# Group sums and log-sum rounding move from VectorE to GpSimd and ScalarE in a fused attention and MLP layer

### What does this kernel compute?

```python
attn = softmax(einsum('bhnd,bhmd->bhnm', q, k) * scale)
gw = softmax(einsum('bhnd,hmd->bhnm', q, gp) / t)        # 20 group weights a token
group_weight = einsum('bhnm,bhkm->bhnk', gw, gw)
attn = attn * group_weight
attn = attn / (attn.sum(axis=2, keepdims=True) + 1e-08)
out = einsum('bhnm,bhmd->bhnd', attn, v)
```

### What was edited?

For the second and third group GpSimd sums the 20 weights by five additions (20 to 10, 5, 2 and the odd one, 1, total), at the step after the exponential; VectorE takes the reciprocal one step later than before, and GpSimd's normalization too is one step later. The first group stays as it was, but for its place in the tables. ScalarE copies the transposed log sums from PSUM into `lse_all` at the head of its step, which frees the bank, and GpSimd, after its work for the step's product, makes `lse_hi` and `lse_lo` from that copy.

```diff
-GW_EXP, GW_SUM, GW_NORM = (1, 18, 62), (2, 19, 63), (3, 20, 64)
+GW_EXP, GW_ADD, GW_SUM, GW_NORM = (1, 18, 62), (None, 19, 63), (2, 20, 64), (3, 21, 65)
...
@@ load_lse (SyncE)
-                for r, part in enumerate((lse_hi, lse_lo)):
-                    if r == 0:
-                        sp.wait_ge(lse_hi_ok, hd + 1)
-                    else:
-                        wait_taken(sp, "lse", hd, 0)
+                for r, (part, done) in enumerate(((lse_hi, lse_hi_ok), (lse_lo, lse_lo_ok))):
+                    sp.wait_ge(done, hd + 1)
...
@@ GpSimd, in each step, after crec and vc
+                if s in GW_ADD:
+                    g, w = GW_ADD.index(s), gw[:, :, 0:GP_NUM]
+                    adds = ((g_halves, w[:, :, 0:10], w[:, :, 10:20]), (g_fifths, g_halves[:, :, 0:5], g_halves[:, :, 5:10]),
+                            (g_pairs, g_fifths[:, :, 0:2], g_fifths[:, :, 2:4]), (g_four, g_pairs[:, :, 0], g_pairs[:, :, 1]))
+                    pool.wait_ge(g_exp, g + 1)
+                    for n, (total, a, b) in enumerate(adds):
+                        if n > 0:
+                            pool.wait_ge(g_add, len(adds) * (g - 1) + n)
+                        pool.tensor_tensor(total, a, b, ALU.add).then_inc(g_add, 1)
+                    pool.wait_ge(g_add, len(adds) * g)
+                    pool.tensor_tensor(gsum[:, :], g_four, g_fifths[:, :, 4], ALU.add).then_inc(g_sum, 1)
...
@@ GpSimd, after x_part and the projections' additions, before the splits
+                for what, hd, _ in turns_at(s):
+                    if what == "lse":
+
+                        wait_taken(pool, "lse", hd, 0)
+                        if hd > 0:
+                            pool.wait_ge(lse_in[(hd - 1) % HG], 32 * ((hd - 1) // HG + 1))
+                        pool.tensor_copy(lse_hi[:, :], lse_all[:, :]).then_inc(lse_hi_ok, 1)
+                        pool.wait_ge(lse_hi_ok, hd + 1)
+                        pool.tensor_tensor(lse_lo[:, :], lse_all[:, :], lse_hi[:, :].bitcast(F32),
+                                           ALU.subtract).then_inc(lse_lo_ok, 1)
+                        pool.wait_ge(lse_lo_ok, hd + 1)
...
@@ ScalarE, side turns at the head of a step
+                elif what == "lse":
+                    if g > 0:
+
+                        act.wait_ge(lse_lo_ok, g)
+                    act.copy(lse_all[:, :], side_ps[0:TT, 0:P]).then_inc(done, 1)
...
@@ VectorE, side turns
-                elif what == "lse":
-                    wait_turn(dve, what, g, part)
-                    if g > 0:
-
-                        dve.wait_ge(lse_in[(g - 1) % HG], 32 * ((g - 1) // HG + 1))
-                    dve.tensor_copy(lse_hi[:, :], side_ps[0:TT, 0:P]).then_inc(lse_hi_ok, 1)
-                    dve.wait_ge(lse_hi_ok, g + 1)
-                    dve.tensor_tensor(lse_lo[:, :], side_ps[0:TT, 0:P], lse_hi[:, :].bitcast(F32),
-                                      ALU.subtract).then_inc(done, 1)
...
@@ VectorE, end of a step
                 if s in GW_SUM:
                     g = GW_SUM.index(s)
-                    dve.wait_ge(g_exp, g + 1)
-                    step(dve.tensor_reduce(gsum[:, :], gw[:, :, 0:GP_NUM], X, ALU.add))
+                    if g == 0:
+                        dve.wait_ge(g_exp, 1)
+                        step(dve.tensor_reduce(gsum[:, :], gw[:, :, 0:GP_NUM], X, ALU.add))
+                    else:
+                        dve.wait_ge(g_sum, g)
                     dve.reciprocal(grec[:, :], gsum[:, :]).then_inc(g_rec, 1)
```

More of the change, by code:

```diff
@@ L257, in metaformer_layer @@
         log_sum, neg_lse = sb("log_sum", [P, TILES]), sb("neg_lse", [P, TILES])
+        lse_all = sb("lse_all", [TT, P])
         lse_hi, lse_lo = sb("lse_hi", [TT, P], F32R), sb("lse_lo", [TT, P], F32R)
@@ L272, in metaformer_layer @@
         z4 = g_hi[:, :].rearrange("p (t r j) -> p t r j", r=P // KRON, j=KRON)
+        g_work = attn_t[:, GROUPS - 1, :]
+        g_halves = g_work[:, 0:10 * NT].rearrange("p (a m) -> p a m", a=NT)
+        g_fifths = g_work[:, 10 * NT:15 * NT].rearrange("p (a m) -> p a m", a=NT)
+        g_pairs = g_work[:, 15 * NT:17 * NT].rearrange("p (a m) -> p a m", a=NT)
+        g_four = g_work[:, 17 * NT:18 * NT]
         x_work = wqkv[:, 0, :, :, :].rearrange("p w k n -> p (w k n)")
@@ L305, in metaformer_layer @@
         g_stacked = [sem(f"g_stacked{h}") for h in range(G_SLOTS)]
-        g_exp, g_rec, g_ok = sem("g_exp"), sem("g_rec"), sem("g_ok")
-        s_mm, s_max, s_exp, s_log, lse_ok, lse_hi_ok = (
-            sem("s_mm"), sem("s_max"), sem("s_exp"), sem("s_log"), sem("lse_ok"), sem("lse_hi_ok"))
+        g_exp, g_add, g_sum, g_rec, g_ok = sem("g_exp"), sem("g_add"), sem("g_sum"), sem("g_rec"), sem("g_ok")
+        s_mm, s_max, s_exp, s_log, lse_ok, lse_hi_ok, lse_lo_ok = (
+            sem("s_mm"), sem("s_max"), sem("s_exp"), sem("s_log"), sem("lse_ok"), sem("lse_hi_ok"), sem("lse_lo_ok"))
         lse_in = [sem(f"lse_in{h}") for h in range(HG)]
@@ L648, in side @@
                 half = slice(part * CH, (part + 1) * CH)
-                if what in ("logit", "lse"):
+                if what == "logit":
                     return
```

### What does the profiler show before the change?

The page is one execution under the profiler, slowest core; times in us unless marked ns, Lnnn a source line. Parts: engine busy times, 40 slices in busy tenths (PEclk is TensorE's granted clock), DMA queues, the critical chain, the costliest instruction groups (busy, mean ns, idle before and its releaser), DMA issues.

```text
span 339.5 us, 6274 instructions; the slowest of 8 cores (334.9 to 339.5 us)
## 1 busy us (share of the span) xinstructions
PE 323.6 (95%) x2065; PEld 213.1 (63%) x2065; DVE 269.4 (79%) x510; ACT 255.6 (75%) x396; POOL 164.4 (48%) x376
## 2 busy tenths in 40 slices
PE   8999888998999999999999989999999999999895
PEld 7878677655756566667675755666566564554662
DVE  4527975698899999989889989899998996565932
ACT  2335995587889989888887889899999996551682
POOL 5480440445574585346665635845534545542400
PEclk9999997699999999999999999999999999999999
DMA  7799725006007334350230553048022040000022
GB/s 183 197 288 261 166 66 125 1 3 139 18 2 177 73 93 111 84 121 2 68 88 1 122 127 90 24 96 186 15 62 50 3 102 11 15 2 12 1 84 103
DMA packets 14290, 28.62 MB, mean 84 GB/s; under 512 B 4370, under 2 KB 9138, under 8 KB 14130
## 3 DMA queue, kind: packets, MB, share of 16 engines
q1 hardware_dynamic: 13250, 26.92, 32.1%
q10 hardware_dynamic: 1008, 1.30, 1.4%
HBM read 6.08 MB, written 1.57 MB: 23 GB/s over the span
## 4 chain that ended last, share of the span: by engine, by line
PE 74%; DVE 11%; issue 6%; ACT 5%; SPq 1%; POOL 1%; DMA 1%; DVEq 0%; POOLq 0%; ACTq 0%
PE ps L968 12%; PE ps L949 11%; PE ps L995 11%; PE ps L930 11%; DVE neg_s L1207 5%; PE ps L869 5%; DVE attn L1226 4%; PE ps L786 3%; PE ps L877 3%; ACT neg_s L709 2%; PE ps L795 2%; PE ps L1059 2%; PE ps L1071 2%; PE ps L1085 2%; PE ps L902 1%
## 5 line engine op out<-in xcount | busy, mean ns | idle before, releaser
L1226 DVE CUSTOM_DVE_ANT_0 attn<-ps,attn 128x1024 f32<-128x1024 f32 x96 | 117.2, 1220 | 31.6 <-PE ps L968 29.6
L709 ACT ACTIVATE neg_s<-neg_s,neg_max 128x1024 f32<-128x1024 f32 x96 | 110.5, 1152 | 28.3 <-DVE neg_s L1207 25.9
L1207 DVE TENSOR_SCALAR_CACHE_REDUCE neg_s<-ps 128x1024 f32<-128x1024 f32 x96 | 116.1, 1215 | 2.2 <-PE ps L930 2.2
L698 ACT ACTIVATE attn<-ps 128x1024 f32<-128x1024 f32 x96 | 97.6, 1016 | 13.2 <-PE ps L949 12.8
L564 POOL TENSOR_TENSOR crec<-csum,minus_one 128x1 f32<-128x1 f32 x96 | 52.6, 548 | 87.3 <-DVE csum L1226 87.0
L968 PE MATMUL ps<-gb_st,ga_st 96*128 96x512 f32 x192 | 71.7, 454 | 1.4 <-DMA gb_st<-g_hi 1.0
L930 PE MATMUL ps<-k_st,q_st 96*128 96x512 f32 x186 | 64.3, 427 | 4.6 <-DVE neg_s L1207 4.5
L949 PE MATMUL ps<-q_st,k_st 98*128 98x512 f32 x192 | 63.8, 414 | 1.9 <-DVE csum L1226 1.5
L995 PE MATMUL ps<-attn,vc 128*32 128x256 f32 x768 | 52.7, 390 | 0.4 <-POOL vc L573 0.4
L930 PEld LDWEIGHTS ps<-k_st,q_st 96*128 96x128 f32 x186 | 31.1, 191 | 24.9 <-DVE neg_s L1207 20.9
L949 PEld LDWEIGHTS ps<-q_st,k_st 98*128 98x128 f32 x192 | 34.4, 192 | 17.9 <-ACT attn L698 8.5
(11 more groups left out here) (118 smaller groups left out, 342.4 us busy)
## 6 DMA issues: line engine op xcount, KB each, us to landing
k_st<-k_hi SPq DMA_DIRECT2D x24, 128.0 KB, 2.4
q_st<-q_hi SPq DMA_DIRECT2D x24, 128.0 KB, 2.3
ga_st<-g_hi SPq DMA_DIRECT2D x24, 128.0 KB, 2.3
gb_st<-g_hi SPq DMA_DIRECT2D x24, 128.0 KB, 2.3
k_st<-k_lo SPq DMA_DIRECT2D x12, 128.0 KB, 2.4
q_st<-q_lo SPq DMA_DIRECT2D x12, 128.0 KB, 2.4
ga_st<-g_lo SPq DMA_DIRECT2D x12, 128.0 KB, 2.3
gb_st<-g_lo SPq DMA_DIRECT2D x12, 128.0 KB, 2.3
```

Source lines behind the costliest of these rows:

```text
L698: act.activation(attn[:, j % RING, :], wide(st_bank(j)), ACT.Exp).then_inc(st_exp, 1)
L709: act.activation(neg_s[:, s % COPIES, :], neg_s[:, s % COPIES, :], ACT.Exp, bias=neg_max[:, s:s + 1], scale=-1.0, accum_out=row_sum[:, s:s ...
L1207: dve.tensor_scalar(neg_s[:, s % COPIES, :], wide(s_bank(s)), -1.0, 3.4e38, ALU.mult, ALU.min, accum_out=neg_max[:, s:s + 1]).then_inc(s_m ...
L1226: dve.tensor_tensor_reduce(a, wide(gg_bank(j)), a, 1.0, 1e-8, ALU.mult, ALU.add, csum[:, j:j + 1]).then_inc(a_ok, 1)
```

### What were the times without the change?

| | |
|---|---|
| time, median of 3 runs | 338.79 us (338.3 to 339.05) |
| profiled execution: time; span of the slowest core | 341.35 us; 339.5 us (cores 334.9 to 339.5) |
| busy: TensorE matmul, VectorE, ScalarE, GpSimd | 95%, 79%, 75%, 48% of the span |
| chain that ended last | TensorE 74%, VectorE 11%, issue 6%, ScalarE 5% |
| VectorE's product (L1226) | 96 of 1220 ns; idle before it 31.6 us, of which 29.6 for TensorE's group product |
| DMA from issue to landing, stacks of q | 2.3 to 2.4 us |

### What was predicted before the run?

TensorE was taken to set most steps, with VectorE's operations counting only where longer than its wait. Terms summed to 2.7 us gained and 2.1 us lost: 338.2 us, 8 times in 10 between 336.0 and 340.8 us.

### What happened to the run time?

New time over old: 1.010, so slower.

| | before | changed |
|---|---|---|
| time, median of 6 runs beside each other | 338.92 us (338.3 to 340.51) | 341.54 us (340.95 to 345.33) |
| ratio to before, 95% interval | | 1.010 (1.006 to 1.014): slower |
| the same again, later | 338.45 us | 343.74 us; 1.0133 (1.0081 to 1.0185) |
| profiled execution: spans of the cores | 334.9 to 339.5 us | 336.2 to 339.9 us |
| busy: VectorE, GpSimd | 269.4, 164.4 us | 263.1, 176.5 us |

The medians are of all runs; the ratios leave out runs in which the cores of a die were disturbed. VectorE is busy 6.3 us less (on the slowest core of each profile), and the kernel takes about 1% longer. These are groups of instructions on GpSimd in the changed kernel (line, operation, count, busy us, mean ns). They stand for the earlier trace rows; the addition of the earlier trace rows takes what it took (574 ns).

A forecast was written before the change was run, and what follows sets the result against it.

The forecast's parts named there:

- the late log sums: At each head GpSimd rounds after the tile's product, so stores land about when TensorE loads weights; charged 0.1 us, 1.2 us in all.
- The way to the other side: Log sums 0.3 us late at eleven heads, TensorE can't make it up: 340.5 us; slower by over 0.2% given 0.35.
- The sums: Two of three group sums of 0.816 us leave VectorE, 1.6 us; 1.2 us gained, their steps having nothing to hide them.
- waiting for GpSimd: GpSimd's five additions, about 2.2 us, reach VectorE's reciprocal some 0.3 us late, twice.
- the later normalization: GpSimd's group normalization comes one step ahead of its transposes; charged 0.3 us.
- The log sums' gain: VectorE loses two operations at each of 12 heads, 6.6 us, mostly hidden; 0.1 to 0.15 us a head gained, 1.5 us.
- The store's landing: A head's second log-sum store takes some 2.3 us to land, the stacks' median; log sums arrive at 164.4 to 164.7 us.

### Why was the prediction wrong?

The forecast was 338.2 us, slightly faster; the kernel takes 341.54 us, 1.0% longer.

**The main cause** is the log sums of the last head. They are rounded by GpSimd behind its work for the step's product, where VectorE had rounded them ahead of it. In the last steps, which have no scores left, TensorE is ready for the tile that needs them before they have landed, as the second store is issued 2.7 us later than before: its weight load waits 1.83 us (core 5), and the products of tiles 87 and 88 start 3.26 us apart (median of the cores) where they started 1.63 us apart. With this one head moved in the kernel before, and nothing else, the kernel took 343.04 us, 1.0115 times as long (1.0076 to 1.0155), as large a loss as the whole change. With GpSimd's two operations put ahead of its wait for the product, or with the last head put back on VectorE, the distance was 1.63 us and no loss was left that clears the noise (1.0009, from 0.9971 to 1.0048, and 1.0005, from 0.9956 to 1.0053); cores at full clock, that is those whose granted clock averaged 0.998 or more, took 334.4 us in both (the kernel before 335.0 us beside them), where the changed kernel's took 336.1 us (the kernel before 334.8 us beside it).

**The step that failed**: the prediction charged the late log sums 0.1 us a head, 1.2 us in all, from one head in the middle of the loop. For that head the estimate held: they would arrive just when TensorE needs them, and in the changed kernel that load waits for nothing, while three other heads of that core wait 0.27 to 0.38 us. But twelve heads are not alike. In the middle of the loop TensorE needs the log sums 6.6 us after their transpose, at the last head, where the scores are gone, after 4.2 us, and GpSimd still takes them only behind the product, its inversion and its scaling. There the weight load waits 1.83 us and nothing behind it makes up for it. The way to the other side that the prediction named, log sums 0.3 us late at eleven heads, had the right operation and the wrong place.

The first head is the other exception. There ScalarE's copy and GpSimd hand the log sums to the queue 0.64 us later than VectorE did (1.25 for 0.61 us after the transpose), the stacks behind them land later, and TensorE's matmuls wait 0.70 to 0.80 us for these. With the log sums back on VectorE tiles 13 to 17 take 12.30 us, with the change 12.92 us. The kernel before takes 12.87 us in its one trace, since on most of its cores the queue spent up to 0.9 us more on issuing the second store; whether it does so in every run isn't known. The forecast had no term for stores that wait in the queue behind the log sums.

**The loss is larger than the late store.** Among cores at full clock the change costs 1.3 us against the kernel before (336.1 against 334.8 us in the same set of runs), and 2.5 us against the kernel in which the sums alone were moved (333.6 us, in another set): by the traces 1.6 us for the wait at the last head, 0.6 us at the first, and 0.4 us more over tiles 68 to 95, whose cause is open. But the time is that of the slowest of eight cores, and against the kernel before it went up by 1.0% in one set of runs and by 1.3% in the other, some 3.4 and 4.5 us. Part of that comes from the pause itself: in the kernels in which the last head waits, the granted clock fell at or right after the pause on 5 of 32 cores traced, which cost the one core of the changed kernel's first trace 1.6 us more; in the kernels without that wait it fell there on none of 32. The Trainium skill, "TensorE: Matmul & The Clock Gate", section "What's actually happening", says that the clock is set "based on how busy the PE has been recently", and these traces agree (5 of 32 against none of 32). Another part is likely the early fall of the clock at 55 to 57 us, which costs a core some 4.2 us (tiles 13 to 17 in 17.05 us on core 4 of the changed kernel, 12.88 to 12.97 us on the others). It came on 4 of 16 cores traced of the changed kernel and on 1 of 8 of the kernel before. Over all traces it came on 7 of the 48 cores whose TensorE had waited for the first head's stores, and on none of the 16 others. That the wait brings it on is not shown, since no run took the first head alone back to VectorE.

**The sums**: 1.6 us of VectorE were to bring 1.2 us, less twice 0.3 us of waiting for GpSimd and 0.3 us for the later normalization: 0.3 us in all. With the sums alone moved the two stretches took 0.58 and 0.55 us less (20.31 for 20.89, 16.76 for 17.31), 1.1 us together, and the kernel 337.32 us, 0.9898 times as long as before (0.9852 to 0.9943). So this term was too small by 0.8 us, and the way to it was another. VectorE's wait for GpSimd is 0.85 us in the changed kernel and not 0.3 (timeline of core 5):

```profile
195.51 0.27 POOL L588 TENSOR_TENSOR gsum<-attn_t 128x32 f32<-128x32 f32 x1
...
195.81 0.35 DVE L1265 RECIPROCAL grec<-gsum 128x32 f32<-128x32 f32 x1 [0.85 <-POOL gsum L588]
```

That is as long as the sum that VectorE no longer computes. What got shorter is its waits for TensorE's group product. The kernel before, core 7, and below it the kernel with the sums alone moved, core 3:

```profile
191.93 0.82 DVE L1240 TENSOR_REDUCE gsum<-gw 128x32 f32<-128x640 f32 x1
...
197.43 1.23 DVE L1226 CUSTOM_DVE_ANT_0 attn<-ps,attn 128x1024 f32<-128x1024 f32 x1 [0.92 <-PE ps L968]
```

```profile
192.69 1.23 DVE L1243 CUSTOM_DVE_ANT_0 attn<-ps,attn 128x1024 f32<-128x1024 f32 x1 [0.22 <-PE ps L985]
...
194.77 0.35 DVE L1261 RECIPROCAL grec<-gsum 128x32 f32<-128x32 f32 x1 [0.85 <-POOL gsum L591]
```

Over the products of tiles 50 to 54 these waits are 1.83 us before (0.91 and 0.92) and 1.13 us with the sums alone moved (0.91 and 0.22). So the gain may lie in the step to which the reciprocal moved as much as in the engine: moving it by one step without GpSimd was not tried.

**The log sums' gain**: 6.6 us of VectorE were to bring 1.5 us. They brought nothing that shows: the long stretch of tiles 24 to 62, with five heads' log sums, takes 102.40 us where it took 102.36. Even with the log sums put first in GpSimd's step, so that no head waits over 0.2 us for them, it takes 102.07 us, 0.3 us less, and the next stretch but one (tiles 68 to 95) 0.4 us more. That TensorE hides these operations was right; that 0.1 us a head would be left was too much.

**The store's landing** was put at 2.3 us, from the larger stacks. From issue to TensorE's load it took 1.87 us at the last head (284.30 to 286.17 us). The Trainium skill, "DMA: Bandwidth & Descriptors", section "Anatomy of one DMA — SWDGE (gpsimd) path", gives a fixed cost of about 2.0 us for DMAs that GpSimd issues, another path than SyncE's here; the 1.87 us of this trace come close to it.

### What carries over to other kernels?

When an operation that feeds a later stage moves to another engine, its place in that engine's order can count more than its length: here the two operations got 0.2 us longer and their result came 2.7 us later. Ask what that engine waits for in front of it. Check the slack at each place where the operation occurs, the last and the first one above all: in a pipeline that drains the consumer comes sooner while the producer's queue is as long as ever, and in one that fills other transfers stand behind it in the queue. A light load taken off an engine that waits for another brought little here; moving the two sums, with the reciprocal one step on, was worth more than all twelve log sums.

### What was not expected of the hardware?

A single wait of TensorE of 1.8 us (1.4 us without a matmul), between stretches in which it is nearly full, was followed on 5 of 32 cores by a fall of the granted clock (0.79 on average over the next 8 us on one of them), and not on the other 27; without the wait the clock fell there on none of 32. On eight cores of which the slowest counts, this pause cost more than its length: the kernel with only the last head moved lost 1.85 us on cores at full clock (336.65 for 334.8 us), and 1.15% of its time, some 3.9 us.
